# Two convolutions and a block code over 16 images: held outputs seven turns apart, x loaded sooner, ScalarE's chunk work in quarters, the flag by TensorE

## The chip, the cores and the metric

One Trainium2 chip, all 8 cores, each with the five engines TensorE (PE in the profile), VectorE (DVE), ScalarE (ACT), GpSimd (POOL) and SyncE (SP), which issues most DMAs. The metric is the device time of one execution in microseconds, that of the slowest core.

## The reference, cut to what matters

x has 16 images of 16 channels, 512 x 512, f32.

```
out = relu(conv3x3(x, w1) + b1)
x   = conv3x3(out, w2) + b2 + x
# block code of the first image (the [0] below), 8x8 blocks
xc  = x - x_left                       # x_left: x moved one column to the right
In_max = abs(xc).max()                 # over all 16 images
x1  = round(xc / lsb) * lsb            # lsb: a power of two that follows from In_max
d1  = blocks of x1[0]                  # per block 16 channels x 64 pixels
a   = [channel 0, channel 1, 1]        # base: least squares per block
r1  = round((a^T (inv(a a^T) a d)) / lsb) * lsb
rr  = where(sum((d1 - r1)^2) <= 10, r1, d1), and d1 where channels 0 and 1 are both flat
return rr + x_left                     # rr is added to every image
```

The code needs In_max, a maximum over all 16 images and all rows, and rr, made from image 0 alone, is added to the outputs of all.

## The kernel before

**Who computes what.** Each core gives 64 rows of every image. It computes these rows exactly (products of split f32 parts). For In_max it guesses from the first rows of the first pair, scales with that, and proves the guess afterwards: all other rows are swept in f16 for an upper bound on their differences. At the end a flag says whether the bound holds; if not, a second stage computes all again exactly (here it is skipped).

**Steps and turns.** Images go in 8 pairs, two pairs to a group. A step is one tile of one pair; every engine runs a loop over the same turns t = 0, 1, 2, ... and does in turn t the part that is its own for steps t, t-1, ... `MAIN` has 536 steps:

- steps 0 to 19: 10 exact tiles of 7 rows for pairs 0 and 1, the *held* outputs: rr does not exist yet, so y goes to `y_scratch` in HBM.
- steps 20 to 475: the sweep, 57 tiles of 8 rows ("quads": one x load, L728, serves two steps) for each of four groups.
- steps 476 to 535: exact tiles of the other six pairs, the tail. Here rr exists, and GpSimd adds it (`result`, L716).

An exact step t: SyncE loads x (`load_x`, L536 to L539, issued in turn t-2); ScalarE rounds it (`high`, L822), GpSimd makes the remainder (`low`, L706); TensorE does conv1 of step t and conv2 of step t-4 (L949 to L953, 18 matmuls each); ScalarE's relu is L850, VectorE splits h (L1266); SyncE copies a seam row (`copy_seam`, L545); VectorE makes y (`y_of`, L1246), the differences (`diff_of`, L1256) and their maximum. Steps of pair 0 store their differences to `d_scratch` (`store_diff`, L569). `diff_of` waits until the store from its buffer, two steps older, has landed.

A sweep step t: TensorE does conv1 of t and conv2 of t-4 in one group of 56 small matmuls (L979 to L997); ScalarE the relu (L865, L861) and y (L871, turn t+5), GpSimd the difference of columns (L735, turn t+6), VectorE for every second step the maximum of a quad of x (`check_x`, L1273) and of two differences (`check_diff`, L1281, turn t+8). The buffers form rings: y and the differences four deep (y of step m waits for the difference of m-4, that for the check of m-4), x seven quads.

**Guess and code.** The guess goes through HBM in turns 20 and 21 (L676: one store of 96 values of 4 bytes each, and a load to all partitions). The code of image 0 is made in four chunks of 128 columns in the sweep, chunk k from turn 52 + 72k on. Its parts are 6 turns apart: load (0), rescaling and rounding on ScalarE (2), sums and products (3 to 8), squares on ScalarE (L917, 9), then, in the same turn, their sum, choice and copy on VectorE (L1118 to L1235, 9), scaling on ScalarE (10), store (11).

**Held outputs.** With rr there, the 20 held outputs come back: load of y and rr, an addition on VectorE (L1456), store to `out`. Before, that starts in turn 481 and goes on every 2 turns, in buffers that lie in the sweep's h16. SyncE's part:

```
def load_final(v):                      # SyncE's turn final_at[v]
    u, i = plan.outs[v], v % 2
    if v >= 2:
        sp.wait_ge(f_stored[i], v // 2 * 16)      # the store of v-2 has landed
    else: ...
    sp.dma_start(fy[:, i, :, :], p.y_scr[v]).then_inc(f_in[i], 16)
    ...
def store_final(v):                     # SyncE's turn final_at[v] + 4
    sp.wait_ge(f_done, v + 1)                     # VectorE's addition, its turn final_at[v] + 2
    sp.dma_start(p.out[u.pair, u.b], fy[:, v % 2, :, :]).then_inc(f_stored[v % 2], 16)
```

In one turn SyncE goes through: seam copy, load of rr for the tail, hold or store, store of differences, `load_x`, guess, chunk, `store_final`, `load_final`. It waits in this order, and what stands behind a wait waits too. Where it has nothing to wait for, it runs ahead of the other engines.

**The bound.** At the end GpSimd takes a maximum over partitions twice (`reduce_parts`, L740): of the sweep's and the weights' figures in turn 521, and of the exact rows' after the last step. VectorE makes the flag from both (L1115, L1381).

## Time and profile before

| | us |
|---|---|
| three runs | 2021.3, 2020.1, 2017.5 (median 2020.1) |
| the profiled execution | 2014.9 |
| its slowest core (2), first to last instruction | 2013.1 |
| its fastest core (7) | 1988.6 |
| core 2 busy: TensorE, VectorE, ScalarE, GpSimd | 1890.5, 1562.2, 1352.4, 1447.5 |

All rows are of core 2, the slowest, unless another core is named. Times count from the first instruction. The granted clock of TensorE is a share of its full 2.4 GHz, on average over a stretch; its levels are 1.0 and 0.5. A DMA share is the mean busy share of the core's 16 DMA engines.

### The profile page before, as it was taken

To read this page: it belongs to the slowest core of one execution; us is meant where nothing else is said; L and a number is where in the kernel's file an instruction comes from. 1 tells how busy PE (TensorE), PEld (TensorE's weight loads), DVE (VectorE), ACT (ScalarE), POOL (GpSimd) and SP (SyncE) were. 2 spreads that over 40 slices of the span, in tenths; PEclk is the share of its full clock that TensorE was granted. 3 is DMA by queue.
4 is the path that set the end of the run, shared out by engine and by line. 5 is a ranking of instruction groups with operands and counts; after the bars stand their busy time and mean duration, and the time that the engine had idled before them with its cause. 6 is when DMAs were issued, how large, how long until landed. Compare 5 with 4: busy or idle time off the path is not lost.

```text
span 2013.1 us, 63483 instructions; the slowest of 8 cores (1988.6 to 2013.1 us)
## 1 busy us (share of the span) xinstructions
PE 1890.5 (94%) x28140; PEld 1088.7 (54%) x28140; DVE 1562.2 (78%) x989; ACT 1352.4 (67%) x1316; POOL 1447.5 (72%) x900
## 2 busy tenths in 40 slices
PE   7997999999999999999999999999999999987995
PEld 5875544444444444444444444444587777766884
DVE  3654799989798989888899888888487686756566
ACT  4543488887788788878887888888754454454451
POOL 4222388898799899989998888888665565554663
PEclk8999999999999999999999999999999899999998
DMA  4569576668666966776678777677168777776563
GB/s 113 141 152 159 100 121 108 97 98 136 92 101 97 139 98 102 105 126 100 91 117 139 107 106 104 103 105 107 42 183 240 215 212 211 223 213 178 158 171 109
DMA packets 194055, 267.77 MB, mean 133 GB/s; under 512 B 27474, under 2 KB 152946, under 8 KB 193778
## 3 DMA queue, kind: packets, MB, share of 16 engines
q0 software_dynamic: 120384, 119.55, 40.9%
q1 hardware_dynamic: 73112, 144.10, 26.6%
q8 instruction: 225, 3.69, 0.7%
q14 instruction: 52, 0.43, 0.1%
q10 hardware_dynamic: 282, 0.00, 0.0%
HBM read 316.23 MB, written 57.17 MB: 185 GB/s over the span
## 4 chain that ended last, share of the span: by engine, by line
PE 32%; POOL 26%; issue 20%; DVE 15%; DMA 3%; ACT 1%; SPq 1%; POOLq 0%; ACTq 0%; DVEq 0%
PE P L979 11%; POOL early_a L735 10%; PE P L988 7%; POOL ot_a L716 6%; DVE most_d_a L1281 6%; POOL xl_a L706 6%; DVE most_x_a L1273 5%; PE P L949 4%; PE P L951 4%; PE P L953 4%; POOL x_a L728 3%; PE P L997 2%; DMA d_scratch<-diff_a 2%; DMA xt_a<-in_x 1%; DVE st_a L1109 1%
## 5 line engine op out<-in xcount | busy, mean ns | idle before, releaser
L735 POOL TENSOR_TENSOR early_a<-y_a 128x1024 f16<-128x1024 f16 x448 | 848.6, 1903 | 189.4 <-ACT y_a L871 149.2
L979 PE MATMUL P<-h_a,w_a 64*64 64x512 f16 x5376 | 670.3, 381 | 24.8 <-ACT y_a L871 14.7
L979 PE MATMUL P<-x_a,w_a 64*64 64x512 f16 x5472 | 682.6, 381 | 4.6 <-issue 4.6
L1281 DVE TENSOR_REDUCE most_d_a<-early_a 128x1 f32<-128x2048 f16 x224 | 511.4, 2283 | 131.2 <-POOL early_a L735 130.6
L865 ACT ACTIVATE h_a<-P,bias 128x1024 f16<-128x1024 f32 x400 | 445.1, 1113 | 198.8 <-PE P L988 195.6
L1273 DVE TENSOR_REDUCE most_x_a<-x_a 128x1 f32<-128x2048 f16 x228 | 518.7, 2277 | 0.1
L871 ACT ACTIVATE y_a<-P,bias2w_a 128x1024 f16<-128x1024 f32 x448 | 498.8, 1113 | 16.1 <-POOL early_a L735 16.0
L979 PEld LDWEIGHTS P<-h_a,w_a 64*64 64x64 f16 x5376 | 267.5, 106 | 391.4 <-issue 212.4
L988 PE MATMUL P<-h_a,w_a 64*32 64x512 f16 x5376 | 446.2, 381 | 0.5 <-issue 0.5
L706 POOL TENSOR_TENSOR xl_a<-xt_a,xh_a 128x1024 fp32r<-128x1024 f32 x80 | 195.0, 2437 | 332.5 <-ACT xh_a L822 315.0
L997 PE MATMUL P<-x_a,w_a 64*32 64x512 f16 x3584 | 423.9, 382 | 1.5 <-issue 1.5
L988 PE MATMUL P<-x_a,w_a 64*32 64x512 f16 x5424 | 376.2, 377 | 3.5 <-PE P L979 1.8
L988 PEld LDWEIGHTS P<-h_a,w_a 64*32 64x32 f16 x5376 | 155.9, 90 | 240.2 <-issue 186.0
L1266 DVE SCALAR_TENSOR_TENSOR h_a<-P,h_a 128x1024 fp32r<-128x1024 f32 x80 | 97.8, 1222 | 231.9 <-ACT h_a L850 231.8
L979 PEld LDWEIGHTS P<-x_a,w_a 64*64 64x64 f16 x5472 | 264.4, 106 | 15.9 <-issue 10.7
L949 PE MATMUL P<-xh_a,w1h 128*128 128x512 f32 x480 | 199.4, 415 | 48.2 <-POOL xl_a L706 40.3
L1256 DVE TENSOR_TENSOR diff_a<-yt_a 128x1024 f32<-128x1024 f32 x80 | 169.6, 2120 | 60.6 <-DMA d_scratch<-diff_a 60.6
L850 ACT ACTIVATE h_a<-P 128x1024 fp32r<-128x1024 f32 x80 | 82.0, 1025 | 194.9 <-PE P L953 194.7
L949 PE MATMUL P<-h_a,w2h 128*128 128x512 f32 x480 | 191.7, 399 | 17.4 <-DMA h_a<-h_a 15.6
L951 PE MATMUL P<-xl_a,w1h 128*128 128x512 f32 x480 | 196.8, 410 | 0.0
L953 PE MATMUL P<-xh_a,w1l 128*128 128x512 f32 x480 | 196.4, 409 | 0.0
L951 PE MATMUL P<-h_a,w2h 128*128 128x512 f32 x480 | 191.3, 399 | 0.0
(123 smaller groups left out, 2136.1 us busy)
## 6 DMA issues: line engine op xcount, KB each, us to landing
x_a<-in_x POOLq DMA_DIRECT2D x228, 512.0 KB, 5.6
xt_a<-in_x SPq DMA_DIRECT2D x80, 384.0 KB, 4.8
out<-ot_a SPq DMA_DIRECT2D x60, 512.0 KB, 4.1
rt_a<-rr_scratch SPq DMA_DIRECT2D x60, 192.0 KB, 3.4
xt_a<-in_x SPq DMA_DIRECT2D x160, 64.0 KB, 4.7
y_scratch<-yt_a SPq DMA_DIRECT2D x20, 512.0 KB, 4.8
h_a<-y_scratch SPq DMA_DIRECT2D x20, 512.0 KB, 3.5
out<-h_a SPq DMA_DIRECT2D x20, 512.0 KB, 5.4
```

Source lines behind the costliest of these rows:

```text
L706: nc.gpsimd.tensor_tensor(out=data(xl, u.e % 2), in0=xt[:, u.e % XR, :, :], in1=data(xh, u.e % 2).bitcast(F32), op=ALU.subtract).then_inc( ...
L735: nc.gpsimd.tensor_tensor(out=d16[:, u.m % DC, :, :], in0=y[:, :, 1:W + 1], in1=y[:, :, 0:W], op=ALU.subtract).then_inc(bd_done, 1)
L865: nc.scalar.activation(to, z, ACT.Relu, bias=p.bias1[:, 2:3]).then_inc(bh_done, 1)
L871: nc.scalar.activation(y16[:, u.m % YC, :, 1:W + 1], bank(P2, u.s), ACT.Identity, bias=bias2w[:, 0:1]).then_inc(by_done, 1)
L949: nc.tensor.matmul(out, wh[:, k, :], high[:, slot, at:at + W], start=False, stop=False, skip_group_check=True)
L951: nc.tensor.matmul(out, wh[:, k, :], low[:, slot, at:at + W], start=False, stop=False, skip_group_check=True)
L953: last = nc.tensor.matmul(out, wl[:, k, :], high[:, slot, at:at + W], start=False, stop=(k == 2), skip_group_check=True)
L979: mm = nc.tensor.matmul(P[to, :], w[rows, k, :], src[rows, k:k + W], start=k == 0, stop=False, skip_group_check=True)
L988: mm = nc.tensor.matmul(P[to, :], w[rows, k, :], src[rows, k:k + W], start=False, stop=k == 2, skip_group_check=True)
L997: mm = nc.tensor.matmul(P[to, :], w[rows, :], src[rows, 1:1 + W], start=False, stop=True, skip_group_check=True)
L1273: nc.vector.tensor_reduce(most_x[:, quad.n:quad.n + 1], quad_x(quad), op=ALU.max, axis=AX.XY, apply_absolute_value=True).then_inc(bx_check ...
L1281: nc.vector.tensor_reduce(most_d[:, g:g + 1], d, op=ALU.max, axis=AX.XYZ, apply_absolute_value=True).then_inc(bd_checked, 1)
```

## The change

Held outputs start in turn 338, right behind the store of the last chunk, and are 7 turns apart (338 to 471), which puts them into the sweep; their buffers are now the tail's own `rt` and `ot`. The x loads of steps 476 to 478 are listed six turns earlier. The sweep's x has eight quads of buffer in place of seven; the first seven are loaded in turns 4, 6, ... 16 in place of 13, 15, ... 25, each later one a turn earlier. ScalarE's work on a chunk is cut into four pieces, one a turn; who needs the whole waits for four. GpSimd's memsets of edges move from before the loop into turn 1. The last maximum over partitions goes: each partition compares its own bound, TensorE counts the partitions that hold, and VectorE compares the count with 128.

```diff
 XAHEAD = 2
+EARLY_X = 6
-XG, HC, YC, DC = 7, 6, 4, 4
-XG_AHEAD = 5
+XG, HC, YC, DC = 8, 6, 4, 4
+XG_AHEAD = 6
+EARLY_QUAD = 4
...
+PARTS = 4
...
-        self.quad_at = {q.at - 2 - XG_AHEAD: q for q in self.quads}
+        self.quad_at = {EARLY_QUAD + 2 * q.n if q.n < XG - 1 else q.at - 2 - XG_AHEAD: q for q in self.quads}
+        again = [u.s for u in self.exact if u.s > 2 and not self.steps[u.s - 3].exact and self.steps[u.s - 3].s > 0]
+        self.x_at = {}
+        for u in self.exact:
+            self.x_at.setdefault(u.s - XAHEAD - (EARLY_X if u.s in again else 0), []).append(u)
...
-FINALS = HELD + 2 * SWEEPS * GROUPS + LAG + 1
+FINALS = HELD + LAG + 6 + BASE_LEAD + 3 * 72 + 66 + 4
...
-            base=HELD + LAG + 6, final=FINALS, stretch=6, spacing=72, apart=2)
+            base=HELD + LAG + 6, final=FINALS, stretch=6, spacing=72, apart=7)
...
+    fr = rt if flag is None else sb("fr", [128, 2, W])
+    fy = ot if flag is None else sb("fy", [128, 2, 2, W])
...
+    def pieces(t, ago):
+        size = 8 // PARTS
+        for part in range(PARTS):
+            k = plan.chunk_at.get(t - ago * plan.stretch - (part if plan.stretch > 1 else 0))
+            if k is not None:
+                yield k, slice(size * part, size * part + size), part
...
                 if flag is None:
                     sp.wait_ge(pad_stored, 32)
-                    sp.wait_ge(by_conv, 2 * len(plan.bounded))
...
-                if t and t + XAHEAD < N and steps[t + XAHEAD].exact:
-                    load_x(steps[t + XAHEAD])
+                if t:
+                    for u in plan.x_at.get(t, []):
+                        load_x(u)
...
                 if t + 1 < N and steps[t + 1].exact:
                     low(steps[t + 1])
+                if flag is None and t == 1:
+                    for at in range(0, TW, PITCH):
+                        nc.gpsimd.memset(h16[:, :, at:at + 16], 0.0)
+                    for at in range(0, 16 + XG * 4 * PITCH, PITCH):
+                        nc.gpsimd.memset(x16[:, at:at + 16], 0.0)
+                    nc.gpsimd.memset(y16[:, :, :, 0:1], 0.0).then_inc(edges, 1)
+                    pool.wait_ge(edges, 4)
...
-            if flag is None:
-                reduce_parts(2)
...
-                if chunk_at(t, 9) is not None:
-                    k = chunk_at(t, 9)
+                for k, r, part in pieces(t, 9):
                     act.wait_ge(c_err, k + 1)
-                    nc.scalar.activation(cp[:, 1, :, :], cp[:, 1, :, :], ACT.Square).then_inc(c_err2, 1)
+                    nc.scalar.activation(cp[:, 1, r, :], cp[:, 1, r, :], ACT.Square).then_inc(c_err2, 1)
...
+            if flag is None:
+                pe.wait_ge(y_done, len(plan.exact))
+                pe.wait_ge(parts_set, 2)
+                nc.tensor.matmul(P2[0:1, 0, 0:1], within[:, :], within[:, :], start=True, stop=True).then_inc(whole_set, 1)
...
-                dve.wait_ge(c_err2, k + 1)
+                dve.wait_ge(c_err2, PARTS * (k + 1))
...
         def bound_all():
             dve.wait_ge(y_max, len(plan.exact))
-            nc.vector.tensor_reduce(p.parts[:, 0:1], maxes[:, :], op=ALU.max, axis=AX.X, apply_absolute_value=True
+            sc_link(nc.vector.tensor_reduce(p.parts[:, 0:1], maxes[:, :], op=ALU.max, axis=AX.X,
+                                            apply_absolute_value=True))
+            ts(sc_link, e(7), p.parts[:, 0:1], 1.0 + 2.0 ** -20, None, ALU.mult)
+            tt(sc_link, e(7), e(6), e(7), ALU.max)
+            nc.vector.tensor_scalar(within[:, :], e(7), 2.0 ** 0.5, p.scales[:, 3:4], ALU.mult, ALU.is_lt
                                     ).then_inc(parts_set, 1)
             dve.wait_ge(whole_set, 2)
-            ts(sc_link, e(7), p.whole[:, 0:1], 1.0 + 2.0 ** -20, None, ALU.mult)
-            tt(sc_link, e(6), e(6), e(7), ALU.max)
-            ts(sc_link, e(6), e(6), 2.0 ** 0.5, p.scales[:, 3:4], ALU.mult, ALU.is_lt)
-            sc_link(nc.vector.tensor_scalar(p.flag[:, :], ev[0:1, 6:7], 1.0, None, ALU.not_equal))
+            sc_link(nc.vector.tensor_scalar(p.flag[:, :], P2[0:1, 0, 0:1], 128.0, None, ALU.not_equal))
```

## Rows read from the trace of the kernel before

**Rows 1.** The page, its first line.
```profile
span 2013.1 us, 63483 instructions; the slowest of 8 cores (1988.6 to 2013.1 us)
```

**Rows 2.** By stage: length; busy PE, PEld, DVE, ACT, POOL; clock; DMA; GB/s.
```profile
124.00:180.00 56.00, 52.82 (x219) 41.70 (x217) 28.13 (x25) 25.74 (x25) 16.89 (x11) 0.97 0.75 158
180.00:229.00 49.00, 33.43 (x232) 20.90 (x236) 22.92 (x20) 9.09 (x9) 0.00 (x0) 0.83 0.79 126
...
1081.00:1425.00 344.00, 343.05 (x7418) 153.52 (x7410) 297.10 (x134) 288.20 (x284) 293.83 (x195) 1.00 0.67 100
...
1513.00:1851.00 338.00, 314.36 (x1297) 250.19 (x1295) 234.10 (x167) 160.75 (x152) 188.60 (x71) 0.96 0.75 219
1851.00:1881.00 30.00, 20.09 (x75) 15.83 (x74) 11.51 (x17) 8.52 (x8) 14.55 (x7) 0.77 0.41 110
1881.00:1974.00 93.00, 93.00 (x401) 74.86 (x400) 62.73 (x53) 47.37 (x45) 59.36 (x21) 1.00 0.59 160
```

**Rows 3.** Instructions of L735, 1200 to 1400 us: ns least/median/most; first, last start.
```profile
L735 POOL TENSOR_TENSOR early_a<-y_a x79: 1888/1900/1902, 1199.1 to 1399.1; 128x1024 f16<-128x1024 f16 x79
```

**Rows 4.** Waits of SyncE's DMA queue, 1513 to 1851 us: total, times, longest.
```profile
SPq L622 <- DMA out<-h_a: 86.8, 17, 6.4
```

**Rows 5.** Core 0: its span, and busy time from 1517 to 1846 us.
```profile
core 0 of [0, 1, 2, 3, 4, 5, 6, 7], span 2007.3 us
...
1517.00:1846.00 329.00, 309.83 (x1294) 246.44 (x1292) 233.58 (x167) 160.32 (x152) 185.64 (x71) 0.98 0.77 225
```

**Rows 6.** Instructions of L1456, the additions of held outputs.
```profile
L1456 DVE TENSOR_TENSOR h_a<-h_a x20: 1211/1382/3109, 1484.1 to 1837.3; 128x1024 f32<-128x1024 f32 x20
```

**Rows 7.** Waits of TensorE in the sweep, 231 to 1081 us.
```profile
PE P L979 <- issue: 6.9, 6, 2.7
PE P L979 <- DMA x_a<-in_x: 5.6, 3, 2.8
```

**Rows 8.** GpSimd's timeline, 160 to 180 us: start, length, instruction.
```profile
171.02 3.01 POOL L728 DMA_DIRECT2D x_a<-in_x  x4
```

**Rows 9.** The chain that ended last, 175 to 230 us.
```profile
176.19 9.04 DMA d_scratch<-diff_a
...
192.25 21.71 DMA d_scratch<-diff_a
```

**Rows 10.** DMA issues: count, KB each, median us from issue to landing.
```profile
d_scratch<-diff_a SPq DMA_DIRECT2D x10, 192.0 KB, 4.3
...
guess_scratch<-guess_a SPq DMA_DIRECT2D x1, 0.4 KB, 21.2
```

**Rows 11.** ScalarE by line: busy us, mean ns; a whole chunk, half its width.
```profile
L917 ACT ACTIVATE xt_a<-xt_a 128x1024 f32<-128x1024 f32 x4 | 4.2, 1055 | 0.0
...
L924 ACT ACTIVATE ab_a<-db_a 128x512 bf16<-128x512 f32 x1 | 0.6, 630 | 0.0
```

**Rows 12.** VectorE's timeline around the squares of chunk 0.
```profile
448.67 1.21 DVE L1118 TENSOR_REDUCE st_a<-xt_a 128x16 f32<-128x1024 f32 x1
...
452.26 2.27 DVE L1281 TENSOR_REDUCE most_d_a<-early_a 128x1 f32<-128x2048 f16 x1
```

**Rows 13.** ScalarE's timeline there.
```profile
452.48 1.11 ACT L871 ACTIVATE y_a<-P,bias2w_a 128x1024 f16<-128x1024 f32 x1
...
457.60 1.11 ACT L871 ACTIVATE y_a<-P,bias2w_a 128x1024 f16<-128x1024 f32 x1
```

**Rows 14.** GpSimd's timeline there; in brackets the idle time before.
```profile
454.68 1.89 POOL L735 TENSOR_TENSOR early_a<-y_a 128x1024 f16<-128x1024 f16 x1 [0.60 <-DVE most_d_a L1281]
```

**Rows 15.** VectorE's timeline at the end.
```profile
2005.30 0.15 DVE L1115 TENSOR_SCALAR ev_a<-whole 128x1 f32<-128x1 f32 x1 [4.33 <-POOL whole L740]
...
2005.93 0.14 DVE L1381 TENSOR_SCALAR flag<-ev_a 1x1 int32<-1x1 f32 x1
```

**Rows 16.** GpSimd by line: the memsets of x's edges.
```profile
L762 POOL MEMSET x_a<- 128x16 f16 x29 | 1.2, 101 | 0.0
```

**Rows 17.** GpSimd's timeline after the first reduction over partitions.
```profile
1858.81 2.33 POOL L706 TENSOR_TENSOR xl_a<-xt_a,xh_a 128x1024 fp32r<-128x1024 f32 x1 [6.82 <-issue]
```

More of the change, by code:

```diff
@@ L327, in run_stage @@
     pb = sb("pb", [128, 3, 8, GW])
-    if flag is not None:
-        fr = sb("fr", [128, 2, W])
-        fy = sb("fy", [128, 2, 2, W])
+    fr = rt if flag is None else sb("fr", [128, 2, W])
+    fy = ot if flag is None else sb("fy", [128, 2, 2, W])
     spark = sb("spark", [128, 1])
@@ L393, in run_stage @@
         h16 = sb("h16", [128, HC, TW], F16)
-        idle = h16[:, :, :].rearrange("p s w -> p (s w)").bitcast(F32)
-        fr = idle[:, 0:2 * W].rearrange("p (s w) -> p s w", s=2)
-        fy = idle[:, 2 * W:6 * W].rearrange("p (s i w) -> p s i w", s=2, i=2)
         zero = h16[:, 0, 16:16 + W]
@@ L409, in run_stage @@
         ev = sb("ev", [128, 12])
+        within = sb("within", [128, 1], F16)
         zeroed = sem("zeroed")
@@ L551, in load_result @@
                 sp.wait_ge(added, adds(plan.outs[u.o - RR]))
+            if flag is None and HELD <= u.o < HELD + RR:
+                sp.wait_ge(f_done, HELD)
             if flag is None:
@@ L714, in result @@
                 pool.wait_ge(stored[i], 16 * stores_in(plan.outs[u.o - OR], i))
+            if flag is None and HELD <= u.o < HELD + OR:
+                pool.wait_ge(f_stored[i], HELD // 2 * 16)
             r = rt[:, u.o % RR, :].rearrange("p (a w) -> p a w", a=1).broadcast_to([128, 2, W])
@@ L757, in _ @@
             nc.gpsimd.memset(guess[:, :], 0.0).then_inc(edges, 1)
-            if flag is None:
-                for at in range(0, TW, PITCH):
-                    nc.gpsimd.memset(h16[:, :, at:at + 16], 0.0)
-                for at in range(0, 16 + XG * 4 * PITCH, PITCH):
-                    nc.gpsimd.memset(x16[:, at:at + 16], 0.0)
-                nc.gpsimd.memset(y16[:, :, :, 0:1], 0.0).then_inc(edges, 1)
-                pool.wait_ge(edges, 4)
             for t in range(N + LAG + 4):
@@ L771, in _ @@
                     k = chunk_at(t, 3)
-                    pool.wait_ge(c_quant, k + 1)
+                    pool.wait_ge(c_quant, PARTS * (k + 1))
                     if k:
@@ L810, in _ @@
                     reduce_parts(1)
-            if flag is None:
-                reduce_parts(2)
     @block.scalar
@@ L1020, in sweep @@
                     pe.wait_ge(w16_ready, 1)
+                    pe.wait_ge(edges, 4)
                 if u.first:
@@ L1197, in chunk_work @@
                 k = chunk_at(t, 3)
-                dve.wait_ge(c_quant, k + 1)
+                dve.wait_ge(c_quant, PARTS * (k + 1))
                 sums(link, G3, cd[:, k % 2])
@@ L1393, in _ @@
                 weights(*SETS[1])
-            dve.wait_ge(edges, 3 if flag is not None else 4)
+            dve.wait_ge(edges, 3)
             for t in range(N + LAG + 5):
```

16 lines of the change are left out of this document (7 added, 9 removed).

## The prediction, made before the change was run

> **What bounds the kernel now.** I read the page first. The span of the slowest core is 2013.1 us [rows 1], and the execution that it belongs to took 2014.9 us, so 1.8 us lie around the span. Then I cut core 2 into stages with the busy-time windows [rows 2]. Five of them come first, and the reader should compare TensorE's busy time and number of matmuls with the length of each.
>
> - From 1881 to 1974, 11 exact steps of the tail: 401 matmuls in 93.0 us with no idle time, which is 36 matmuls and 8.38 us to a step. That is TensorE's own price of an exact step.
> - From 1513 to 1851, 36 steps (1297 matmuls) in 338.0 us. At 8.38 they would take 301.7. So 36.3 us are lost, 23.6 of them as idle time, and the rest at a granted clock of 0.96.
> - From 1851 to 1881, two steps in 30.0 us: 13 lost.
> - From 1081 to 1425, the sweep after the last chunk: TensorE is busy for 343.05 of 344.0 us. GpSimd's differences start every 200.0 us / 78 = 2.564 us [rows 3], so a sweep step costs 2.564 us and TensorE alone sets it. VectorE is busy for 86% and GpSimd for 85%.
> - From 180 to 229, the passage from the first exact steps into the sweep: 49.0 us, of which TensorE is busy for 33.4, at a clock of 0.83.
>
> The waits of the DMA queue say what is special about 1513 to 1851. SyncE stood 86.8 us, 17 times, before the load of a held output, until a held output's store had landed [rows 4]. That follows from the code. Before, held outputs are two turns apart; `store_final(v-2)` and `load_final(v)` fall into the same turn of SyncE, and the load waits for that store to land. Everything behind it in SyncE's order waits too: the seam copy and the x load for the step two turns on. So x comes late, ScalarE, GpSimd and TensorE follow, and the clock drops on top. Core 0 has the same stretch in 329.0 us [rows 5], 27.3 lost. The steps from 1881 on run the same code without held outputs, and lose nothing.
>
> **The change, part by part.** I sum against the profiled execution, 2014.9 us. It lies below the three timed runs (2017.5 to 2021.3), so the forecast, made on this basis, may come out some microseconds low.
>
> *Held outputs out of the tail.* Their turns now run from 338 to 475, and the tail keeps 60 steps of one kind. From 338.0 to 301.7: -36 us on core 2, -27 on core 0. The bounds are -36 and 0 (if x were late for another reason).
>
> *Held outputs in the sweep.* One every seven turns, which is 7 x 2.564 = 17.95 us. VectorE is busy for 297.1/344 of that, 15.5 us, and has 2.45 free. GpSimd is busy for 293.8/344, 15.3 us, and has 2.6 free [rows 2]. The addition took 1.21 us at the least, 1.38 as a median, 3.11 at most [rows 6]. In the sweep it meets a busy GpSimd more often than in the tail, so I expect some 2 us: it just fits, and VectorE's lag after one addition is gone before the next. The transfers fit too: 512 KB in, 512 KB out and 224 KB of results are 1.28 MB; the tail moved 160 GB/s at a DMA share of 0.59 [rows 2], so 1.28 MB takes 4.7 us of all engines, 0.26 of 17.95 us, on top of 0.67. That makes 0.93. During chunk transfers, TensorE had six waits that the profile gives as issue, 6.9 us in all, the longest 2.7 [rows 7]. I take +3 us, with bounds of 0 and 20 x 2.7 = +54. SyncE has no other work in this stretch but the x loads of steps 476 to 478. These must now be listed earlier, because SyncE no longer runs ahead: it is paced by the additions. With EARLY_X they go out some eight turns ahead; I cost that at nothing.
>
> A rule that speaks against this part: one and the same addition took from 1.21 to 3.11 us [rows 6]. The Trainium skill, page "GPSIMD Engine Reference", section "Specifications", says that GpSimd's SBUF interfaces are shared with VectorE, with contention when a VectorE instruction has two SBUF inputs, as this addition has. The rival on VectorE below is what that would do here.
>
> *x of the sweep, earlier.* Seven four-row loads go out in turns 4 to 16 instead of 13 to 25; all later ones go out one turn earlier, with eight buffers. In the old order four of them are issued back to back at 171 us [rows 8], when GpSimd has nothing left to wait for. The store of differences at 176.19 then took 9.0 us to land [rows 9], where the median is 4.3 [rows 10]: 4.7 us that I expect back. From 124 to 180, 219 matmuls (6.1 steps, 51.0 us) took 56.0 [rows 2]: 5.0 us lost, with two such loads in the stretch. That goes too, but seven loads now lie among exact steps. Each costs between 0 and 2.5 us (5.0 over two); I take 0.8, since even turns put them behind the x load that SyncE has already issued: +5.6. Net -4.
>
> *The passage itself.* The second long landing, 21.7 us at 192.25 [rows 9], holds `diff_of` on VectorE, and behind it y, the second convolutions and the first sweep steps. It comes right behind the store of the guess, whose 0.4 KB took 21.2 us [rows 10]. The change does not touch that store, nor its turn. I keep this loss (0), with a bound of -14: 49.0 us, less the 4.7 that I have already counted, against the 30 that four second convolutions with a sweep step each (half of 8.38 and 2.56) and one more sweep step need.
>
> Whose landing it is, can be weighed with a page. The rows show 96 pieces of 4 bytes landing in 21.2 us [rows 10]. The Trainium skill, "DMA: Bandwidth & Descriptors", "Specifications", says that below 512 bytes the engine does a read-modify-write. By that, the guess's store is slow by itself and stays; if the burst of x loads were the cause, the sum would be lower by 14, which is a rival below.
>
> In the sweep itself TensorE waited three times for x, 5.6 us, the longest 2.8 [rows 7]. One turn more of lead is 2.56 us: -5 (bounds 0 and -5.6).
>
> *ScalarE's chunk work in quarters.* A whole takes 1.06 us, half a width 0.63 [rows 11], so a quarter lies between 0.26 and 0.63. Three of the four uses leave room behind them. The squares don't. Their quarters run in ScalarE's turns 54 to 57 after the chunk's start, but VectorE still waits for all four in its turn 54, before it sums. In the trace that sum began at 448.67 [rows 12]. ScalarE's turn 57 has its y at 452.48 to 453.59 [rows 13]; with the last quarter the squares are complete at about 454.0. So VectorE stands 5.3 us, and everything behind the sum moves by that: the check of differences from 452.26 to 457.6, its end to 459.8. GpSimd's difference that was waiting for exactly this check began at 454.68 [rows 14]; now 459.9 to 461.8. ScalarE's y that needs the buffer freed by it (four outputs later) began at 457.60 [rows 13]; now 461.8, 4.2 us late. ScalarE's free time per step is 2.564 - 288.2/344 x 2.564 = 0.4 us [rows 2], so TensorE stands about 3.8 us, in each of four chunks. With a little for the clock and the whole-width squares no longer in the way: +17 us. Bounds: 0 (if the rings give more than I count) and +24.
>
> *The flag.* VectorE waits 4.33 us for GpSimd's maximum over partitions, until 2005.30 [rows 15]. Instead come three more small links (0.15 us each, as at 2005.30), one tiny matmul, and the comparison: the flag comes at about 2002.1 instead of 2005.93. -4 us (bounds -3.5 and -5.5).
>
> *No price.* GpSimd's memsets of edges move behind the third `low`; there they lie in GpSimd's wait for ScalarE's next conversion; uncovered, the most of them (29) would cost 1.2 us once [rows 16]. The first reduction over partitions stays in the tail: GpSimd's next `low` still starts 6.82 us after the reduction itself [rows 17], so I leave the 13 us lost of 1851 to 1881.
>
> Core 2: -36 + 3 - 4 - 5 + 17 - 4 = -29, so 1984. Core 0: -27 and the same rest, -20, from 2007.3 [rows 5]: 1987. The slowest core ends there; with 1.8 us around it, **1989 us**.
>
> **The rivals.**
>
> 1. *The burst made the long landing at the passage.* For it: four loads in a row just before. Against: they had landed 20 us earlier than it did, and the guess's store lies between. Then 14 more come off: 1975.
> 2. *VectorE's wait for the fourth quarter costs nothing.* For it: VectorE idles for 14% of the late sweep. Against: in the trace GpSimd already waits for this very check. Then 1989 - 17 = 1972. With rival 1 as well: 1958.
> 3. *VectorE is full.* If each addition takes 3.11 us, VectorE needs 18.6 us in every 17.95, and 20 x 0.66 = 13 us come on: 1999.
> 4. *Slower.* Each load and store of a held output comes as one burst of 1.28 MB; if each keeps TensorE's instructions or x away as in the chunk transfers, 20 gaps of g us come on. It decides from g = 1.9 on, (2024 - 1986)/20; the longest of before was 2.7, which gives 2040. Against: a chunk's transfers are in far smaller pieces, and TensorE did not wait so in the tail.
> 5. *The tail does not change*, because x is late for another reason: 1989 + 27 = 2016.
>
> **How the numbers follow.** Forecast 0.50, rival 1 0.16, rival 2 0.11, both 0.03, rival 3 0.10, rival 4 0.06, rival 5 0.04. No change means within 0.2%, about 4 us, which is as much as a measurement of this kernel can tell. Faster: 0.50 + 0.16 + 0.11 + 0.03 + 0.10 = 0.90; same 0.04 (rival 5 ends at its edge); slower 0.06. The range holds the forecast (1976 to 2002 by its own bounds) and rivals 1 to 3, and leaves out 13 in 100 beyond and some tails: 1960 to 2012.
>
> **What would show it.** In the profile after: the tail from step 476 on at 8.38 us a step but for the two steps around the reduction; SyncE with no long wait on a store; VectorE idle for some 5 us before the sum of squares of each chunk, and TensorE idle for 3 to 4 us some six steps later; the landing of 20 us at the passage still there; the late sweep still at 2.564 us a step. I am wrong if the tail still has idle time from late x, if the late sweep slows, or if TensorE does not stop behind the squares.

## The result, and the profile after

The changed kernel takes 1991.7 us (median of four runs, 1988.7 to 1995.2) against 2019.7 for the kernel before (four runs): a ratio of 0.9862, with a 95% interval from 0.9842 to 0.9883. That is 1.4% faster, 28.0 us. The forecast was 1989. Of its terms one missed by 18 us and two by 4 to 6, a stretch that it doesn't speak of gave 8, and the others came out within 1.3. In some executions the cores of one die are granted a lower clock and take some per cent longer; times and ratios here are of the other executions.

The slowest core is now core 4; before it was core 2. To keep the cores' scatter out, the table gives means over all eight cores. A stretch runs from the start of ScalarE's relu of its first step to that of its last. The table is of the profiled executions, which took 2014.9 and 1995.2 us, 19.7 apart; their mean core gained 22.7, the median time 28.0.

| stretch | before, us | after, us | difference | forecast |
|---|---|---|---|---|
| first instruction to step 0 | 26.1 | 18.4 | -7.7 | none |
| steps 3 to 24 (early quads, passage) | 186.8 | 177.3 | -9.5 | -4 |
| steps 24 to 340 (x lead, quarters) | 852.7 | 860.4 | +7.6 | +12 |
| steps 340 to 474 (late sweep, now with held outputs) | 343.8 | 364.6 | +20.8 | +3 |
| steps 486 to 522 (tail, now without them) | 331.4 | 302.1 | -29.3 | -36 (core 2), -27 (core 0) |
| steps 522 to 535 (first reduction) | 120.1 | 120.4 | +0.3 | 0 |
| step 535 to the end (flag) | 39.4 | 34.2 | -5.2 | -4 |
| span | 2001.4 | 1978.7 | -22.7 | |

The first line of the page, and then core 4 by stage (columns as in [rows 2]):

```profile
span 1993.4 us, 63532 instructions; the slowest of 8 cores (1958.8 to 1993.4 us)
```

```profile
122.00:173.00 51.00, 51.00 (x220) 40.97 (x219) 30.62 (x26) 26.08 (x25) 14.22 (x8) 1.00 0.76 172
173.00:213.00 40.00, 30.84 (x246) 18.57 (x244) 23.12 (x23) 9.54 (x10) 0.00 (x0) 0.91 0.64 101
1078.00:1448.00 370.00, 353.61 (x7426) 154.73 (x7426) 328.26 (x154) 288.67 (x285) 300.20 (x195) 0.99 0.87 164
1536.00:1838.00 302.00, 302.00 (x1296) 243.36 (x1295) 217.90 (x149) 160.34 (x152) 199.01 (x72) 1.00 0.62 168
1838.00:1866.00 28.00, 19.58 (x73) 15.61 (x73) 11.31 (x15) 8.53 (x8) 14.14 (x6) 0.82 0.36 94
1866.00:1959.00 93.00, 93.00 (x401) 74.94 (x400) 65.09 (x55) 47.08 (x45) 59.21 (x21) 1.00 0.60 161
```

Against [rows 2]: the tail (1536 to 1838) is TensorE's alone, 302.00 busy of 302.00 us, where 314.36 of 338.00 had been busy. The two steps around the reduction (1838 to 1866) are as before. The late sweep (1078 to 1448) is not full any more: 370.0 us for as many steps as took 344.0, 353.6 of them busy. VectorE is busy for 89% of it and GpSimd for 81%, so neither is full. The DMA share went from 0.67 to 0.87.

The waits of SyncE's queue in the tail, where [rows 4] had 86.8 us behind stores of held outputs (columns as there):

```profile
SPq L559 <- DVE h_a L1284: 127.1, 32, 5.5
SPq L571 <- POOL ot_a L734: 13.8, 4, 4.4
```

Both are waits for the engine that makes what is to be moved. No line names a store any more.

The waits of TensorE in the late sweep, 1078 to 1448:

```profile
PE P L1001 <- issue: 5.7, 5, 2.4
PE P L992 <- issue: 5.3, 7, 1.6
PE P L1010 <- issue: 4.8, 3, 3.3
```

These are 15.8 us in 15 gaps in which TensorE waited for nothing that the profile shows. The DMA queue that brings instructions (packets, MB, share of the 16 engines), in this stretch and then in the tail:

```profile
q8 instruction: 60, 0.98, 1.1%
```

```profile
q8 instruction: 10, 0.16, 0.2%
```

And the additions of held outputs, to set beside [rows 6]:

```profile
L1475 DVE TENSOR_TENSOR ot_a<-ot_a,rt_a x20: 1209/1544/2436, 1075.4 to 1441.4; 128x1024 f32<-128x1024 f32 x20
```

They take 1.54 us as a median, 2.4 at most, about what the forecast used.

The squares of chunk 0, on VectorE, GpSimd, ScalarE and TensorE (timelines: start, length, instruction, in brackets the idle time before and what ended it):

```profile
435.55 2.28 DVE L1291 TENSOR_REDUCE most_x_a<-x_a 128x1 f32<-128x2048 f16 x1
443.58 1.22 DVE L1136 TENSOR_REDUCE st_a<-xt_a 128x16 f32<-128x1024 f32 x1 [5.76 <-ACT xt_a L932]
...
446.73 2.27 DVE L1299 TENSOR_REDUCE most_d_a<-early_a 128x1 f32<-128x2048 f16 x1
```

```profile
449.16 3.73 POOL L753 TENSOR_TENSOR early_a<-y_a 128x1024 f16<-128x1024 f16 x2 [6.16 <-DVE most_d_a L1299]
```

```profile
443.14 0.41 ACT L932 ACTIVATE xt_a<-xt_a 128x256 f32<-128x256 f32 x1
...
451.13 1.12 ACT L887 ACTIVATE y_a<-P,bias2w_a 128x1024 f16<-128x1024 f32 x1 [3.77 <-POOL early_a L753]
```

```profile
452.40 0.40 PE L992 MATMUL P<-h_a,w_a 64*64 64x512 f16 x2 [3.52 <-ACT y_a L887]
```

Read them in this order. VectorE ends its check of x at 437.83 and stands 5.76 us until ScalarE's fourth quarter (443.14 to 443.55) is there. So its check of differences comes at 446.73. GpSimd has waited 6.16 us for that check, ScalarE's y has then waited 3.77 us for GpSimd, and TensorE 3.52 us for that y. It is the chain that the prediction worked out from [rows 12 to 14], link by link: 5.3, then 4.2 for y, then 3.8.

The first exact steps, on the chain that ended last (start, length):

```profile
168.45 4.13 DMA d_scratch<-diff_a
...
179.27 18.04 DMA d_scratch<-diff_a
```

The store of differences that took 9.04 us at 176.19 in [rows 9] now takes 4.13. The one behind the store of the guess still takes 18.0; it was 21.7. On six cores it takes 18 to 20, but 12 on core 3 and 9 on core 2, where steps 19 to 24 took 29.5 us in place of 37.5 to 42.0. Why it is short on core 2, in this execution, is open. The store of the guess itself, on core 4:

```profile
guess_scratch<-guess_a SPq DMA_DIRECT2D x1, 0.4 KB, 8.8
```

VectorE at the end, and GpSimd at the start:

```profile
1986.67 0.22 DVE L1397 TENSOR_SCALAR within_a<-ev_a,scales 128x1 f16<-128x1 f32 x1
1987.23 0.15 DVE L1400 TENSOR_SCALAR flag<-P 1x1 int32<-1x1 f32 x1 [0.35 <-PE P L1120]
```

```profile
10.22 2.35 POOL L722 TENSOR_TENSOR xl_a<-xt_a,xh_a 128x1024 fp32r<-128x1024 f32 x1 [5.35 <-ACT xh_a L838]
```

The flag waits 0.35 us for TensorE's count, where [rows 15] had 4.33 for GpSimd. GpSimd's first `low` follows ScalarE's conversion at once.

### The profile page after: what moved, and what is told of

It reads as the page before. It is cut to its first block, busy times and chain, and to the rows that moved or that the text cites. A ratio compares the mean times of both kernels' runs of the same rounds, so it can differ in the third digit from the quotient of the medians.

```text
span 1993.4 us, 63532 instructions; the slowest of 8 cores (1958.8 to 1993.4 us)
## 1 busy us (share of the span) xinstructions
PE 1889.6 (95%) x28141; PEld 1080.3 (54%) x28141; DVE 1578.5 (79%) x989; ACT 1358.6 (68%) x1364; POOL 1458.2 (73%) x903
## 3 DMA queue, kind: packets, MB, share of 16 engines
q0 software_dynamic: 120384, 119.55, 41.9%
## 4 chain that ended last, share of the span: by engine, by line
PE 43%; POOL 27%; issue 15%; DVE 9%; ACT 2%; DMA 2%; SPq 1%; POOLq 0%; ACTq 0%; DVEq 0%
PE P L992 17%; POOL early_a L753 11%; PE P L1001 11%; POOL ot_a L734 7%; POOL xl_a L722 6%; PE P L962 4%; PE P L964 4%; PE P L966 4%; DVE most_d_a L1299 3%; PE P L1010 2%; DVE most_x_a L1291 2%; POOL x_a L746 2%; DMA d_scratch<-diff_a 1%; DMA xt_a<-in_x 1%; ACT y_a L887 1%
## 5 line engine op out<-in xcount | busy, mean ns | idle before, releaser
L992 PE MATMUL P<-h_a,w_a 64*64 64x512 f16 x5376 | 677.6, 383 | 30.1 <-ACT y_a L887 19.9
L992 PE MATMUL P<-x_a,w_a 64*64 64x512 f16 x5472 | 689.7, 383 | 5.4 <-issue 5.3
L887 ACT ACTIVATE y_a<-P,bias2w_a 128x1024 f16<-128x1024 f32 x448 | 498.7, 1113 | 23.3 <-POOL early_a L753 18.3
L1001 PE MATMUL P<-h_a,w_a 64*32 64x512 f16 x5376 | 451.3, 383 | 5.8 <-issue 5.8
L1010 PE MATMUL P<-x_a,w_a 64*32 64x512 f16 x3584 | 429.5, 384 | 8.0 <-issue 8.0
L1001 PE MATMUL P<-x_a,w_a 64*32 64x512 f16 x5424 | 382.5, 380 | 9.4 <-issue 7.6
L1274 DVE TENSOR_TENSOR diff_a<-yt_a 128x1024 f32<-128x1024 f32 x80 | 183.4, 2292 | 48.6 <-DMA d_scratch<-diff_a 48.5
L962 PE MATMUL P<-xh_a,w1h 128*128 128x512 f32 x480 | 193.8, 404 | 18.0 <-POOL xl_a L722 15.0
L962 PE MATMUL P<-h_a,w2h 128*128 128x512 f32 x480 | 190.5, 397 | 10.2 <-ACT P L846 8.4
L734 POOL TENSOR_TENSOR ot_a<-yt_a,rt_a 128x1024 f32<-128x1024 f32 x60 | 186.5, 3108 | 18.3 <-DVE yt_a L1264 15.6
L964 PE MATMUL P<-xl_a,w1h 128*128 128x512 f32 x480 | 192.7, 401 | 0.0
L966 PE MATMUL P<-xh_a,w1l 128*128 128x512 f32 x480 | 192.1, 400 | 0.0
```

The lines of the kernel that those rows point to most:

```text
L734: nc.gpsimd.tensor_tensor(out=ot[:, i, :, :], in0=yt[:, u.e % YR, :, 0:W], in1=r, op=ALU.add).then_inc(added, 1)
L887: nc.scalar.activation(y16[:, u.m % YC, :, 1:W + 1], bank(P2, u.s), ACT.Identity, bias=bias2w[:, 0:1]).then_inc(by_done, 1)
L962: nc.tensor.matmul(out, wh[:, k, :], high[:, slot, at:at + W], start=False, stop=False, skip_group_check=True)
L964: nc.tensor.matmul(out, wh[:, k, :], low[:, slot, at:at + W], start=False, stop=False, skip_group_check=True)
L992: mm = nc.tensor.matmul(P[to, :], w[rows, k, :], src[rows, k:k + W], start=k == 0, stop=False, skip_group_check=True)
L1001: mm = nc.tensor.matmul(P[to, :], w[rows, k, :], src[rows, k:k + W], start=False, stop=k == 2, skip_group_check=True)
```

## The experiments

All twelve start from the changed kernel. Times are medians, in us; ratios are to the kernel before, in runs on the same chip. The chips differ a little (the kernel before took 2014 to 2023), so ratios are what compares. Stretches are means over eight cores of one execution, as above. A stretch scatters even where kernels share its code. In steps 52 to 340 the nine kernels with squares in quarters took 781.7 to 789.6, the four with whole squares 771.5 to 775.4. Steps 19 to 24 took 38.8 to 43.2 in all kernels but the one before, guess_late, quads_late and best2.

| kernel | time | ratio, 95% interval | start | steps 3 to 19 | 19 to 24 | 24 to 52 | 52 to 340 | 340 to 474 | 486 to 522 | 522 to 535 | end |
|---|---|---|---|---|---|---|---|---|---|---|---|
| before | 2019.7 | 1 | 26.1 | 140.0 | 46.9 | 74.8 | 777.9 | 343.8 | 331.4 | 120.1 | 39.4 |
| changed | 1991.7 | 0.9862 (0.9842 to 0.9883) | 18.4 | 138.4 | 38.9 | 76.0 | 784.3 | 364.6 | 302.1 | 120.4 | 34.2 |
| sq_whole | 1975.6 | 0.9804 (0.9768 to 0.9840) | 17.7 | 136.5 | 42.1 | 76.0 | 771.5 | 366.8 | 302.1 | 120.4 | 34.4 |
| reduce_back | 1999.7 | 0.9930 (0.9896 to 0.9964) | 25.7 | 136.1 | 40.6 | 76.0 | 785.9 | 363.8 | 302.1 | 120.4 | 38.0 |
| finals_tail | 1975.1 | 0.9798 (0.9758 to 0.9838) | 18.1 | 136.9 | 41.9 | 76.3 | 784.9 | 344.4 | 305.3 | 121.6 | 34.4 |
| finals_spread | 1990.8 | 0.9864 (0.9809 to 0.9920) | 17.5 | 137.2 | 41.6 | 75.5 | 783.6 | 365.0 | 302.1 | 120.4 | 34.5 |
| no_transfer | 1975.9 | 0.9779 (0.9738 to 0.9819) | 17.9 | 137.7 | 42.4 | 75.5 | 789.6 | 345.6 | 302.1 | 119.9 | 34.1 |
| guess_late | 1994.0 | 0.9863 (0.9829 to 0.9896) | 18.2 | 139.0 | 29.7 | 86.9 | 781.7 | 364.5 | 302.1 | 120.5 | 34.5 |
| quads_late | 2000.1 | 0.9889 (0.9855 to 0.9923) | 17.6 | 134.9 | 52.3 | 76.1 | 786.7 | 365.2 | 302.1 | 120.4 | 34.5 |
| load_late | 1986.6 | one run | 17.2 | 136.8 | 38.8 | 76.9 | 787.2 | 363.3 | 302.0 | 120.2 | 34.5 |
| parts_dma | 1985.5 | 0.9810 (0.9779 to 0.9841) | 18.3 | 137.9 | 43.2 | 76.6 | 788.4 | 365.3 | 302.1 | 110.9 | 34.1 |
| parts1 | 1982.9 | two runs | 17.0 | 136.8 | 41.6 | 76.6 | 773.5 | 366.5 | 302.1 | 120.4 | 34.4 |
| best | 1953.2 | 0.9666 (0.9640 to 0.9692) | 18.2 | 138.3 | 42.7 | 76.6 | 775.4 | 344.6 | 304.7 | 111.2 | 34.1 |
| best2 | 1946.8 | 0.9634 (0.9608 to 0.9660) | 17.8 | 135.7 | 36.1 | 75.8 | 773.0 | 345.3 | 305.4 | 110.4 | 34.1 |

**Squares in one piece (sq_whole).**

```diff
-                for k, r, part in pieces(t, 9):
+                if chunk_at(t, 9) is not None:
+                    k = chunk_at(t, 9)
                     act.wait_ge(c_err, k + 1)
-                    nc.scalar.activation(cp[:, 1, r, :], cp[:, 1, r, :], ACT.Square).then_inc(c_err2, 1)
+                    nc.scalar.activation(cp[:, 1, :, :], cp[:, 1, :, :], ACT.Square).then_inc(c_err2, 1)
...
-                dve.wait_ge(c_err2, PARTS * (k + 1))
+                dve.wait_ge(c_err2, k + 1)
```

> The changed kernel with the squares of a chunk in one piece again; everything else stays. Theory (VectorE's wait for the fourth quarter stops TensorE): in the trace of the changed kernel VectorE idles 5.5 to 6.1 us before the sum of squares, and in chunks 0, 1 and 3 steps 58 and 59 after the chunk's start take 3.3 to 3.6 and 0.3 to 2.4 us too long. All of that goes, 3 x 5 us, and the whole-width squares cost some 0.5 us a chunk: 1992 - 13 = 1979. Rival (TensorE stops there for another reason, VectorE's wait is covered): the idle time before the sum goes, the long steps stay, 1992.

Steps 52 to 340 went from 784.3 to 771.5: 12.8 less, as the theory has it, and more than the scatter. VectorE's timeline of core 5, its slowest, shows the sum at once behind the check of x, with no idle time:

```profile
431.36 2.28 DVE L1292 TENSOR_REDUCE most_x_a<-x_a 128x1 f32<-128x2048 f16 x1
433.55 1.21 DVE L1137 TENSOR_REDUCE st_a<-xt_a 128x16 f32<-128x1024 f32 x1
```

So the wait for the fourth quarter cost some 13 us, and the rival is out.

**GpSimd's last reduction back (reduce_back).** VectorE's links at the end are those of the kernel before.

```diff
+            if flag is None:
+                reduce_parts(2)                   # GpSimd, behind its last turn
...
-                nc.tensor.matmul(P2[0:1, 0, 0:1], within[:, :], within[:, :], start=True, stop=True).then_inc(whole_set, 1)
...
```

> The changed kernel with GpSimd's last maximum over partitions back, and no count on TensorE; the memsets stay in turn 1. The changed kernel starts its first ScalarE relu at 18.4 us on average over the cores, the kernel before at 26.1, and its end is 5.2 us shorter. Theory (a GpSimd that ended with this reduction holds up its first ordinary instruction in the next execution): the relu comes at 26 again, and 5 us come on at the end, 1992 + 13 = 2005. Rival (the memsets that were moved made the start): the relu stays at 18, and only the 5 us come on, 1997.

Step 0 came at 25.7 again, with the memsets still in turn 1, and the end took 38.0, which is 3.8 more and not 5. ScalarE's first conversion of x and GpSimd's first `low`, on core 0:

```profile
7.75 1.06 ACT L840 ACTIVATE xh_a<-xt_a 128x1024 fp32r<-128x1024 f32 x1 [4.01 <-DMA xt_a<-in_x]
```

```profile
15.83 2.33 POOL L722 TENSOR_TENSOR xl_a<-xt_a,xh_a 128x1024 fp32r<-128x1024 f32 x1 [10.97 <-issue]
```

What `low` needs is there at 8.81; it starts at 15.83, with no wait that the profile shows. In the changed kernel it starts 0.15 us behind the conversion. This comes with the flag's edit and not with the memsets. Nothing of that edit lies ahead of the first `low`, so it is argued that what ran last on GpSimd in one execution decides how `low` starts in the next; memsets that GpSimd runs before (up to 4.87 us) start on time in both. The Trainium skill, "GPSIMD Engine Reference", section "Instruction dispatch", says that the first call of a freshly loaded routine of GpSimd pays some 6 us that no instruction of the profile shows. 7.0 us here and 6.8 in [rows 17] fit that; that it is this load is argued, not shown.

**Held outputs in the tail, with an earlier store (finals_tail).** Their buffers lie in h16, as before.

```diff
-FINALS = HELD + LAG + 6 + BASE_LEAD + 3 * 72 + 66 + 4
+FINALS = HELD + 2 * SWEEPS * GROUPS + LAG + 1         # 481, as before
-            base=HELD + LAG + 6, final=FINALS, stretch=6, spacing=72, apart=7)
+            base=HELD + LAG + 6, final=FINALS, stretch=6, spacing=72, apart=2)
...
-                if stage_of(plan.final_at, t, 4) is not None:
-                    store_final(plan.final_at[t - 4])
+                late = 3 if flag is None else 4
+                if stage_of(plan.final_at, t, late) is not None:
+                    store_final(plan.final_at[t - late])
```

> The changed kernel with the held outputs in the tail again (turn 481 on, two turns apart, in buffers in h16), but their store one turn of SyncE earlier, so that a load finds the store of two outputs ago a turn old. Theory (the tail of before lost its time to SyncE's wait for a store's landing, and the sweep of the changed kernel loses 20.8 us to the held outputs' transfers): the stretch from step 340 to 474 goes from 364.6 back to 344, and steps 486 to 522 stay near 302, 1992 - 20 = 1972. Rival (in the tail the held outputs' traffic makes x late whatever SyncE does): 344 in the sweep, but some 330 in the tail, 2000.

344.4 in the sweep and 305.3 in the tail: the theory. The waits of SyncE's queue in the tail, core 4:

```profile
SPq L563 <- DVE h_a L1286: 105.7, 36, 4.7
...
SPq L640 <- DMA out<-h_a: 0.7, 1, 0.7
```

One wait of 0.7 us for a store has remained of 17 with 86.8 us [rows 4]. The tail of before lost its time to one turn of SyncE's order; the traffic itself costs 3.2 us. What TensorE waits for there over 0.4 us is GpSimd's `low`, 2.2 us a core; no such gap is put down to issue.

**Loads apart from stores (finals_spread).**

```diff
                 sp.wait_ge(f_stored[i], v // 2 * 16)
+                if flag is None:
+                    y = max(w.m for w in steps[:FINALS + 7 * v - 6] if w.m is not None)
+                    sp.wait_ge(by_done, y + 1)
```

> The changed kernel, with each load of a held output held back by three turns (until ScalarE has made the y of the step six behind), so that it does not start with the store of the output before it. Theory (a burst of store and load on top of x keeps TensorE's instructions away): half of each burst is gone, steps 340 to 474 lose some 10 us in place of 20.8, 1982. Rival (all the traffic counts, not the burst) and rival (VectorE's additions are it): the loss stays at 20, 1992.

The loads now went out 5 to 14 us behind the stores (cores 0, 4 and 7), where they had followed at 0.4, and the stretch took 365.0: that load and store come together is not what costs. A single transfer drawn out in time wasn't tried. TensorE's waits in it, core 4:

```profile
PE P L995 <- issue: 7.6, 9, 1.6
PE P L1004 <- issue: 4.1, 4, 2.5
PE P L1013 <- issue: 2.1, 3, 1.2
```

There are still 16 of them, 13.8 us.

**Additions without the transfers (no_transfer).**

```diff
+            if v >= 2 and flag is None:           # load_final
+                return
...
+            if v < HELD - 2 and flag is None:     # store_final
+                return
```

> The changed kernel with all 20 additions of held outputs in the sweep, but without the transfers of most: only the first two are loaded and only the last two stored (18 loads and 18 stores are left out, so 18 held outputs are not written). Theory (the transfers keep TensorE's instructions away): steps 340 to 474 go from 364.6 back to some 346 us, 1992 - 18 = 1974. Rival (VectorE's 20 additions, or their meeting with GpSimd, are it): the stretch stays at 365, 1992.

345.6 us, with 18 of 20 held outputs left out. All 20 additions are there, and they are not shorter. TensorE's waits, and the additions, core 4:

```profile
PE P L996 <- issue: 1.7, 2, 1.2
```

```profile
L1481 DVE TENSOR_TENSOR ot_a<-ot_a,rt_a x20: 1216/1744/2820, 1071.3 to 1412.0; 128x1024 f32<-128x1024 f32 x20
```

On the eight cores 15 gaps of TensorE over 0.4 us remain in the stretch, of 95 in the changed kernel; the kernel before had 3. So it is the transfers and not VectorE, and by finals_spread it makes no difference whether loads and stores come together or apart.

**The guess later (guess_late), the loads of x later (quads_late), the guess's load alone (load_late).** In the two kernels with the guess's load moved, VectorE uses the guess in turn 33.

```diff
-                if flag is None and t == 2 * GUESS + LAG + 2:    # guess_late: store of the guess
+                if flag is None and t == HELD + LAG + 2:
...
-                if flag is None and t == 2 * GUESS + LAG + 3:    # guess_late and load_late: its load
+                if flag is None and t == HELD + LAG + 3:
...
-        self.quad_at = {EARLY_QUAD + 2 * q.n if q.n < XG - 1 else q.at - 2 - XG_AHEAD: q for q in self.quads}
+        self.quad_at = {q.at - 2 - XG_AHEAD: q for q in self.quads}      # quads_late
```

> The changed kernel with the store and the load of the guess six turns later, behind the last store of differences. Theory (these two transfers of small pieces make the stores of differences around them land in 18 to 20 us): the last two such stores land in 4 us, steps 19 to 24 take some 30 us in place of 39 to 42, and 1992 - 9 = 1983. Rival (the stores are slow there for another reason): their landing stays at 18 to 20 us, and the time at 1992.

> The changed kernel with the first seven loads of the sweep's x back in turns 12, 14, ... 24 (before the change they were in 13, 15, ... 25), nothing else. Theory (the earlier loads took a burst out of the way of the stores of differences): steps 13 to 24 go from 91.6 back to some 102 us, 1992 + 10 = 2002, and the seven loads among the exact steps 3 to 13 give back their 1.6. Rival (the passage is set by the guess's transfers alone): steps 13 to 24 stay within 3 us, 1992.

> The changed kernel with only the load of the guess six turns later; its store stays where it was. If the store's pieces of 4 bytes alone make the stores of differences land late, steps 19 to 24 stay at 39 to 43 us and steps 24 to 52 at 76. If the load (128 reads of the same 384 bytes) does, steps 19 to 24 go to 30, and steps 24 to 52 take some 10 more. If both do, something between in both.

With the guess out of the way steps 19 to 24 took 29.7 us, the 30 that the prediction gave as a bound. But steps 24 to 52 took 10.9 more, and the time stayed: the store of the guess holds up whatever is there, and in the sweep that was TensorE. It isn't a wait for the guess, for which VectorE stood 2.6 us on one core, 0.4 on another and not at all on six; TensorE's gaps over 0.4 us that are put down to issue grew from 1.3 to 6.3 us a core. Moving only its load changed nothing there (38.8 and 76.9), and the store of differences still took 16.5. The stores of differences on the chain, first of load_late, then of quads_late:

```profile
161.36 3.91 DMA d_scratch<-diff_a
...
172.06 16.54 DMA d_scratch<-diff_a
```

```profile
163.38 9.67 DMA d_scratch<-diff_a
...
179.11 26.99 DMA d_scratch<-diff_a
```

In quads_late GpSimd issues five loads of x back to back again, as in [rows 8]:

```profile
158.01 3.75 POOL L746 DMA_DIRECT2D x_a<-in_x  x5
```

There both stores are late: 9.7 us beside the burst, as in [rows 9], and 27.0 behind burst and guess. Its steps 3 to 19 took 3.6 us less than those of the changed kernel, its steps 19 to 24 13.4 more. So each of the two, the burst and the guess's store of 96 pieces of 4 bytes, costs the passage some 9 to 13 us. How so small a store holds up other transfers is open: on core 4 of the changed kernel the one behind it lands 12 us after it has landed itself. Writing the guess in another form wasn't tried.

**The first reduction through HBM (parts_dma).** VectorE takes the maximum in turn N - 6.

```diff
-                if flag is None and t == N - 15:
-                    reduce_parts(1)
...
+                if flag is None and t == N - 13:      # SyncE
+                    sp.wait_ge(parts_set, 1)
+                    sp.dma_start(p.p_scr.rearrange("a (p k) -> (a p) k", k=8), p.parts[:, :]).then_inc(guess_out, 16)
+                if flag is None and t == N - 11:
+                    sp.wait_ge(guess_out, 32)
+                    sp.dma_start(early[:, 2048:3072], p.p_scr.broadcast_to([128, 1024])).then_inc(guess_in, 16)
...
```

> The changed kernel without GpSimd's first maximum over partitions: the 128 x 8 figures go through HBM to all partitions (one store of 4 KB, one load of 4 KB into each of 128 partitions, two turns apart), and VectorE takes the maximum six turns later. Theory (GpSimd stands 13 us around that reduction, and TensorE behind it): steps 522 to 524 go from 28.1 to some 17 us, 1992 - 11 = 1981. Rival (what GpSimd gives is lost to the two transfers, which delay x as the guess's did the stores): the two steps shorten, their neighbours lengthen by as much, 1992.

Steps 522 to 524 took 16.8 us, two plain steps. Of the 11.3, 1.8 came back in steps 524 to 535.

**All of ScalarE's chunk work in one piece (parts1).** `PARTS = 1`, nothing else.

> The changed kernel with all of ScalarE's chunk work in whole pieces again, not the squares alone. If the other quarters are worth something (before, the whole pieces stopped TensorE for some 2 us a chunk), steps 52 to 340 take 771.5 + 8 = 780 us and the time is some 1984; if not, 772 and 1976, as with the squares alone.

Steps 52 to 340 took 773.5, beside 771.5 with the squares alone in one piece. The other quarters are not worth 8 us; the 2.0 lie within the scatter.

**The combined kernels (best, best2).** The first takes sq_whole, finals_tail and parts_dma together. The second has, besides,

```diff
+    def slot(u):                                  # buffer of the differences of step u
+        return (u.e // 2 + u.e) % DR              # 0, 1, 1, 0, 0, 1, ... for 0, 1, 0, 1
```

> The changed kernel with three of the edits tried one by one: squares in one piece, held outputs in the tail with an earlier store, the sweep's figures through HBM instead of GpSimd's reduction. If they don't meet each other, their stages add: -12.7 (steps 52 to 340), -20.2 + 4.7 (sweep and tail of the held outputs), -9.5 (steps 522 to 535): 1992 - 38 = 1954, a ratio of 0.967 to the kernel before. Rival (in the tail the held outputs meet the transfers of the figures, or the slowest core keeps some of it): 1965, 0.973.

> As the combined kernel of this call, and the differences' two buffers are used in the order 0, 1, 1, 0, 0, 1, ... in place of 0, 1, 0, 1, so that VectorE waits for a store that is three steps old and no longer two. Theory (steps 19 to 24 are set by the long landing of a store of differences that shares its buffer): one more step of some 6.5 us is hidden, 1948, 0.964. Rival (the next link, y or the held store, is late just the same): no change against the combined kernel, 1954.

The stages add: 1953.2. With the other order of the buffers steps 19 to 24 went from 42.7 to 36.1, 6.6 us, one step as expected, though the scatter of this stretch is 4.4, and the time to 1946.8, 0.9634 (0.9608 to 0.9660) of the kernel before. All six of its times (1939.3 to 1949.4) lie below the five of best (1949.5 to 1958.1), on the same chip. best2 is faster than the kernel before and than the changed one. Its tail on core 4, with the held outputs (columns as in [rows 2]):

```profile
1489.00:1797.00 308.00, 303.81 (x1300) 243.25 (x1299) 249.72 (x167) 160.47 (x153) 204.24 (x73) 1.00 0.86 236
```

The DMA share is 0.86, as high as in the changed kernel's late sweep, and TensorE is busy for 303.8 of 308.0 us.

## Why the prediction was right or wrong, point by point

**Held outputs out of the tail: right.** -36 for core 2 and -27 for core 0; core 2 went from 338.2 to 302.1 and core 0 from 329.7 to 302.0. (The price of 8.38 us a step isn't quite what its row gives, 93.0/401 x 36 = 8.35; 8.39 came.) The reason holds too: finals_tail takes the wait on the store away in another manner, and the tail is whole again with all the traffic in it.

**Held outputs in the sweep: the step that failed.** The term was "+3 us, with bounds of 0 and 20 x 2.7 = +54"; it measured +20.8, 2.72 us a step in place of 2.564. The prediction names a slower late sweep as a sign that it is wrong, and here it is. It gave its attention to VectorE, which it found just to fit, and took the transfers to fit because 0.26 and 0.67 of DMA make 0.93. VectorE did fit: rival 3 is out by no_transfer, where 20 additions cost 1.8 us in all. The rule of the Trainium skill that the prediction set against this part ("GPSIMD Engine Reference", section "Specifications": contention where a VectorE instruction has two SBUF inputs) fits the additions, 1.2 to 2.4 us for the same work and up to 2.8 in no_transfer, but does not show in the time. That it is GpSimd that lengthens them was not tried. What happened is the mechanism of rival 4, at g = 20.8/20 = 1.0 us for each output, below the 1.9 from which it would have decided. That load and store come as one burst is not the reason: apart, they cost the same (finals_spread).

What the gaps are, the trace's packet records tell further. In steps 340 to 474 the eight cores have 95 gaps of TensorE over 0.4 us. Every one of them ends 2.2 to 3.1 us after the start of a packet of 16,384 bytes in the instruction queue. There are 59 or 60 such packets in the stretch, one in 6 us, so that is no chance; about one in five is followed by a gap. One of them on core 4 starts at 1119.86 us, and TensorE goes on 2.18 us later:

```profile
1122.04 0.53 PE L1001 MATMUL P<-h_a,w_a 64*32 64x512 f16 x1 [2.43 <-issue]
```

The Trainium skill, "Runtime: NRT & Kernel Launch", section "Instruction fetch mechanics", says that an engine's instructions come in blocks of 16 KiB over a DMA queue of its own; the packets agree, with 248 of TensorE's instructions to each in the late sweep (14852 to 60) and 259 in the tail (2591 to 10). So TensorE most likely stood for its next block, late among busy DMA engines. In the tail it goes through these 2591 instructions (matmuls and weight loads) in 302 us, in the late sweep through 14852 in 370, 4.7 times as many in a microsecond. That would be why the same traffic costs 3 us there, none of it in such gaps, and 21 here. The coincidence is shown; that the block was late because of these transfers is shown as far as the gaps go with them (95 to 15 in no_transfer). The gaps are not all of it: TensorE stands 15.0 us of the late sweep as a mean of the cores, where it had stood 0.7. The other 6.5 of the 20.8 us are longer busy time for the same matmuls, on four cores beside a granted clock of 0.986 to 0.995 (1.00 before); what makes the rest of that is open.

**Early quads and the passage: right in kind, too small.** -4 was forecast and -9.5 measured; -6 to -10 in the other kernels that have the passage of the changed one. The loads among exact steps cost 1.6 us in steps 3 to 13, not 5.6. The passage gave 8.0 in place of 4.7; in the other runs, with 41 to 43 us, it gave 4 to 6. The weighing of whose landing it is holds: the long one stayed at 18 to 20 us on six cores, and guess_late and load_late tie it to the guess's store. That store's own 0.4 KB took 9 to 16 us on the six cores where the profile has it, without the burst, and 10 to 21 before, with it. The rule of the Trainium skill that the prediction drew on here ("DMA: Bandwidth & Descriptors", section "Specifications", on transfers below 512 bytes) agrees so far that it stayed slow by itself; that a read-modify-write makes it so, no run shows. Rival 1 is out: the burst made the shorter landing (on core 3 it stayed at 9.8 us without it) and lengthened the longer one (27.0 in quads_late), but did not make it.

**x lead and quarters: right in the links, a little too dear.** The squares cost 12.8 (sq_whole) and not 17. In chunks 0, 1 and 3 step 58 took 2.7 to 3.6 us too long on every core (3.8 were forecast), and step 59 up to 2.4. In chunk 2 VectorE stood 5.5 us as well, but no step was longer. There steps 246 and 247, the last of a group, have no y, and so the rings have two steps to spare; that is argued from the code and wasn't tried. Three chunks of four are the difference between 17 and 13. Rival 2 is out. The lead of x shows as forecast: TensorE's three waits for x [rows 7] are gone, and what remains of +7.6 without the squares is -5.2, for -5. The lead was not tried by itself, and the scatter of the stretch is as large, so its price is not shown.

**The flag: right**, -5.2 within its bounds of -3.5 to -5.5. As a mean of the cores, the time from VectorE's last maximum of differences to the flag fell by 3.7 us (5.06 to 1.40), for -4. The other 1.5 lie behind the flag, where reduce_back has them too, so they are not the flag's. **The first reduction: right**, no change.

**The start: not seen.** [rows 17] showed how GpSimd stands 6.8 us behind a reduction over partitions. The prediction used that for the one in turn 521 alone. With the last reduction, which the change removes, went a cost of the same size at the start of an execution, 7.7 us. The trace of before shows it, GpSimd idle for 10.6 us ahead of its first `low`, put down to issue:

```profile
15.47 2.33 POOL L706 TENSOR_TENSOR xl_a<-xt_a,xh_a 128x1024 fp32r<-128x1024 f32 x1 [10.61 <-issue]
```

The start has no term in the sum; the memsets that lie there were given no price.

So 1989 came close to 1991.7 by luck: a cost that was put 18 us too low met four gains beyond the forecast that make up about as much (7.7 at the start, 5.5 in the passage, 4.4 in the chunks, 1.2 at the end). Rivals 1 to 3 and 5 are out; of rival 4 the mechanism is there, at half its price. And the place of the held outputs, which the change moved, was not what cost: with one store a turn earlier they cost 3.2 us in the tail, and 20.8 in the sweep.

## What to carry to other kernels

Where a queue waits in program order, look first for the one turn that puts a wait in front of other work; moving the work elsewhere can pay for it in another place. Adding DMA shares says when the DMA engines are full, not what a wait costs: here TensorE, at 40 instructions in a microsecond, lost 21 us at a share of 0.87, and at 8.4 instructions in a microsecond some 3 at 0.86 (best2). If a piece of work is cut up so that it comes over several turns, its reader has to move by as many turns.

## What was not expected of the hardware

- In a kernel that ends with a reduction over partitions GpSimd starts its first `low` 7 us late (reduce_back: 25.7 us to step 0; the changed kernel: 18.4). That the execution before leaves this behind is argued.
- Behind a store of 96 pieces of 4 bytes other stores of the core land in 15 to 20 us on most cores, in 4 without it, with DMA shares of 0.6; moved into the sweep, with its load, it costs TensorE 10.9 us (guess_late), where the load alone costs 0.9 (load_late).
- Eight figures of each of 128 partitions, brought to all partitions over HBM, cost TensorE 1.8 us in the tail, where GpSimd's reduction cost 11.3 (parts_dma).
